# Five shared PSUM banks, one bank for the experts' first products, and no padding tile in the expert lists

### What does this kernel compute?

```python
x = L0_attn_x
for l in range(4):
    xn = _layernorm(x)
    s = attn[l](xn)      # l=0: sin(30 * QK/scale) V;  l=1: clustered + local softmax;  l=2: gated scan;  l=3: causal softmax
    g = _silu(ffn[l](xn))
    x = x + s * g
# attention of 0, 1, 3: 16 heads of 8
# ffn 0: top-2 of 8 experts, down(silu(gate(x)) * up(x)), F = 256
# ffn 1: one of 8 experts,   W2(relu(W1 x + b1)) + b2,    F = 512
# ffn 2: dense,              W2q(relu(W1q x + b1)) + b2,  F = 512, weights quantized to -1, 0, 1
# ffn 3: top-2 of 8 experts, as ffn 1
```

### What does the change do?

The kernel's PSUM becomes seven banks in one tensor beside `py`. Banks 0 to 4 are shared by the ring's items: an item of two banks takes 0 and 1 or 2 and 3, an item of one bank takes the bank given longest ago, the highest of equals, and each waits for the items that hold its banks. First products have bank 5 alone, second products bank 6. The router's ranks (`rk`) now fit in one bank. The number of tiles computed for a half falls from a multiple of four (`NTILES`: 40, 24, 40) to `FULL` (39, 23, 39 in layers 0, 1 and 3); loads and stores of rows still cover four tiles. The tiles' planned places spread over the same stretches.

```diff
+FULL = [TOP[l] * HT + NE - 1 if TOP[l] else 0 for l in range(4)]
...
-        n = NTILES[l]
+        n = FULL[l]
         firsts += [(a + (b - a) * j / n, ("fu", l, h, j)) for j in range(n)]
...
-        if kind == "fu" and j % QUAD == QUAD - 1:
+        if kind == "fu" and (j % QUAD == QUAD - 1 or j == FULL[l] - 1):
             out.append((at, ("ys", l, h, j // QUAD)))
...
+BANKS = 7
+SHARED = 5
+FIRST_OF_TWO = (0, 2)
+
+def wide(item):
+    return item[0] in ("sq", "sk", "sc", "sin", "max", "aug", "exp")
+
+def placed_in_banks():
+    given, holder, first_uses, found = [0] * BANKS, [None] * BANKS, [0] * BANKS, {}
+    for n, item in enumerate(PLAN):
+        if item[0] == "down" and item[3]:
+            if item[3] == CHUNKS - 1:
+                given[found["down", item[1], item[2], 0][0]] = n
+            continue
+        if item not in RING and item not in FIRST and item not in SECOND:
+            continue
+        if wide(item):
+            b = min(FIRST_OF_TWO, key=lambda b: (max(given[b], given[b + 1]), b))
+            mine = (b, b + 1)
+        else:
+            b = SHARED if item in FIRST else SHARED + 1 if item in SECOND else min(range(SHARED), key=lambda b: (given[b], -b))
+            mine = (b,)
+        assert max(given[m] for m in mine) < KEPT
+        first_uses[b] += 1
+        found[item] = (b, first_uses[b], sorted({holder[m] for m in mine if holder[m]}, key=lambda x: PLACES[x]))
+        for m in mine:
+            given[m], holder[m] = KEPT if item[0] == "down" else n + 1, item
+    return found
...
 def slot_of(item):
-    return (RING[item] - 1) % 2
+    return PLACED[item][0]
 def use_of(item):
-    return (RING[item] - 1) // 2 + 1
+    return PLACED[item][1]
...
-        ring = ctx.enter_context(nc.psum_tensor("ring", [P, 2, 2, 512], F32))
-        pf = ctx.enter_context(nc.psum_tensor("pf", [P, 2, 512], F32))
-        pd = ctx.enter_context(nc.psum_tensor("pd", [P, TILES, D], F32))
+        ring = ctx.enter_context(nc.psum_tensor("ring", [P, BANKS, 512], F32))
...
-                if kind in IN_RING:
-                    slot = slot_of(item)
-                    buf = ring[:, slot]
-                    if use_of(item) > 1:
-                        pe.wait_ge(used[slot], use_of(item) - 1)
+                if item in PLACED:
+                    buf = banks(item)
+                    for x_ in PLACED[item][2]:
+                        pe.wait_ge(*used_at(x_))
...
                 elif kind == "fu":
-                    if bank_use(item) > 1:
-                        pe.wait_ge(f_used[bank_of(item)], bank_use(item) - 1)
                     for c in range(4):
-                        last = mm(pf[:, bank_of(item), c * P:(c + 1) * P], wbuf[:, n % NW, c * P:(c + 1) * P],
+                        last = mm(buf[:, 0, c * P:(c + 1) * P], wbuf[:, n % NW, c * P:(c + 1) * P],
                                   xsT[:, s_, (i % QUAD) * P:(i % QUAD + 1) * P], start=True, stop=True)
```

More of the change, by code:

```diff
@@ L226, in experts @@
             second(min(t, open_[0][0] + 4 * UP_GAP) if open_[0][0] + 4 * UP_GAP < t else t)
-        n, q = (NTILES[l], j // QUAD) if kind == "fu" else (0, 0)
+        n, q = (FULL[l], j // QUAD) if kind == "fu" else (0, 0)
         if kind == "fu" and j == 0:
@@ L236, in experts @@
                 out.append((t, ("wl", l, h, j + NW - SECOND_LAG)))
-            if j % QUAD == 2 and q + 1 < n // QUAD:
+            if j % QUAD == 2 and QUAD * (q + 1) < n:
                 out.append((t + SECOND_GAP, ("tt", l, h, q + 1)))
-                if q + 2 < n // QUAD:
+                if QUAD * (q + 2) < n:
                     out.append((t + SECOND_GAP, ("xl", l, h, q + 2)))
@@ L315 @@
 SECOND = numbers(("down", "fd"))
-SUMMED = numbers(("down", "fd"), lambda x: x[0] == "fd" or x[3] == CHUNKS - 1)
 TILE_P = numbers(("sin", "exp"))
@@ L342, with last_of_quad @@
 QUAD_BEFORE, SECOND_BEFORE = {}, {}
+def last_of_quad(l, q):
+    return min(QUAD * q + QUAD, FULL[l]) - 1
 for n, (_, l_, h_, i_) in enumerate(QUAD_X):
@@ L345 @@
         _, lb, hb, ib = list(QUAD_X)[n - 2]
-        QUAD_BEFORE["tt", l_, h_, i_] = ("fu", lb, hb, QUAD * ib + QUAD - 1)
+        QUAD_BEFORE["tt", l_, h_, i_] = ("fu", lb, hb, last_of_quad(lb, ib))
 firsts = list(FIRST)
@@ L361, in passed @@
     return sum(x[0] == kind and also(x) for x in PLAN[:PLACES[item]])
+BANKS = 7
[24 more added lines that the diff above has]
+    return found
+KEPT = 10 ** 9
+PLACED = placed_in_banks()
 def slot_of(item):
-    return (RING[item] - 1) % 2
+    return PLACED[item][0]
 def use_of(item):
-    return (RING[item] - 1) // 2 + 1
-def bank_of(item):
-    return (FIRST[item] - 1) % 2
+    return PLACED[item][1]
 def hidden(item):
     return (FIRST[item] - 1) % HB
-def bank_use(item):
-    return (FIRST[item] - 1) // 2 + 1
 class Order:
@@ L549, in program @@
         ready = sem("ring_filled")
-        used = [sem(f"ring_slot{s}_used") for s in range(2)]
+        used = [sem(f"bank{s}_used") for s in range(BANKS)]
         f_ready = sem("first_product")
-        f_used = [sem(f"first_product_bank{s}_used") for s in range(2)]
         d_ready = sem("second_product")
-        d_used = sem("second_product_used")
         av_done = sem("values_summed")
@@ L602, in wait_filled, with banks @@
             eng.wait_ge(ready, RING[item])
+        def banks(item):
+            return ring[:, slot_of(item):slot_of(item) + (2 if wide(item) else 1), :]
         def used_at(item):
             return used[slot_of(item)], use_of(item)
-        def bank_used_at(item):
-            return f_used[bank_of(item)], bank_use(item)
         def quad_slot(table, item):
@@ L691, in _ @@
                     slot, use = quad_slot(QUAD_Y, item)
-                    sp.wait_ge(d_used, SUMMED["fd", l, h, QUAD * i + QUAD - 1])
+                    n = last_of_quad(l, i) % QUAD + 1
+                    sp.wait_ge(*used_at(("fd", l, h, QUAD * i + n - 1)))
                     rows = ys_d[h][i * QUAD * P:(i + 1) * QUAD * P, :].rearrange("(n p) d -> p n d", p=P)
@@ L726, in _ @@
                     if use > 1:
-                        pool.wait_ge(d_used, SUMMED[before["fd", slot]])
+                        pool.wait_ge(*used_at(before["fd", slot]))
                     before["fd", slot] = ("fd", l, h, i)
@@ L942, in _ @@
                         pe.wait_ge(gamma_sum, 2)
-                    if bank_use(item) > 1:
-                        pe.wait_ge(f_used[bank_of(item)], bank_use(item) - 1)
-                    mm(pf[:, bank_of(item), :], w12[:, i * P:(i + 1) * P], tokens_T(l, g),
+                    mm(buf[:, 0, :], w12[:, i * P:(i + 1) * P], tokens_T(l, g),
                        start=True, stop=True).then_inc(f_ready, 1)
@@ L948, in _ @@
                     up = ("up", l, g, i)
-                    pe.wait_ge(*bank_used_at(up))
-                    if i == 0:
-                        pe.wait_ge(d_used, SUMMED["down", l, g, CHUNKS - 1] - 1)
+                    pe.wait_ge(*used_at(up))
+                    buf = banks(("down", l, g, 0))
                     for j in range(TILES):
-                        last = mm(pd[:, j, :], hT[:, hidden(up), j * P:(j + 1) * P], w22[:, i, :], start=i == 0 and j == 0,
+                        last = mm(buf[:, 0, j * P:(j + 1) * P], hT[:, hidden(up), j * P:(j + 1) * P], w22[:, i, :], start=i == 0 and j == 0,
                                   stop=i == CHUNKS - 1, skip_group_check=True)
@@ L958, in _ @@
                     mm(buf[:, 0, 0:HT * NE], below[:, :], hsum[:, :, :].rearrange("p t e -> p (t e)"), start=True, stop=True)
-                    last = mm(buf[:, 1, 0:HT * NE], ones[:, :], hsum[:, :, :].rearrange("p t e -> p (t e)"), start=True, stop=True)
+                    last = mm(buf[:, 0, HT * NE:2 * HT * NE], ones[:, :], hsum[:, :, :].rearrange("p t e -> p (t e)"), start=True, stop=True)
                 elif kind == "tt":
@@ L978, in _ @@
                     up = ("fu", l, g, i)
-                    pe.wait_ge(*bank_used_at(up))
-                    if SUMMED[item] > 1:
-                        pe.wait_ge(d_used, SUMMED[item] - 1)
+                    pe.wait_ge(*used_at(up))
                     n = (TILE_W["wl", l, g, i] - 1) % NW
@@ L984, in _ @@
                     for c in range(chunks):
-                        last = mm(pd[:, 0, :], hT[:, hidden(up), c * P:(c + 1) * P], wbuf[:, n, o + c * D:o + (c + 1) * D],
+                        last = mm(buf[:, 0, 0:D], hT[:, hidden(up), c * P:(c + 1) * P], wbuf[:, n, o + c * D:o + (c + 1) * D],
                                   start=c == 0, stop=c == chunks - 1)
@@ L1012, in _ @@
                 me.turn()
-                if kind in IN_RING:
-                    buf = ring[:, slot_of(item)]
+                if item in PLACED:
+                    buf = banks(item)
                 def release(ins):
@@ L1101, in _ @@
                     act.wait_ge(d_ready, SECOND[SECOND_BEFORE[item]])
```

(27 more changed lines are left out.)

### Where does the old version spend its time?

One profiled execution on the slowest core, in us unless ns is written; L12 is line 12 of the kernel. 1 busy time (PEld: TensorE's weight loads), 2 busy tenths in 40 slices (PEclk: granted clock), 3 DMA queues, 4 the chain that ended last, 5 costly groups with the idle time before them and its releaser, 6 DMA issues.

```text
span 2070.8 us, 35338 instructions
## 1 busy us (share of the span) xinstructions
PE 1682.3 (81%) x13504; PEld 1212.3 (59%) x13588; DVE 1103.1 (53%) x2661; ACT 944.7 (46%) x1472; POOL 552.9 (27%) x598
## 2 busy tenths in 40 slices
PE   3676878765867888898989897889989859999987
PEld 2344656654645666566666555566767637666654
DVE  3665664465646655546464756544554633544354
ACT  3876555443556544243434332334445324454432
POOL 0015246334252321041111102512121271221122
PEclk8566898787878789798989896879999988999976
DMA  7002345333333221021212000132323223433311
GB/s 223 1 12 70 110 130 152 121 93 113 105 108 107 84 90 47 5 78 62 85 62 80 11 6 12 33 99 83 120 85 101 94 93 108 130 119 114 96 31 37
DMA packets 113542, 171.38 MB, mean 83 GB/s; under 512 B 13920, under 2 KB 85472, under 8 KB 113248
## 3 DMA queue, kind: packets, MB, share of 16 engines
q0 software_dynamic: 35072, 128.22, 19.7%
q1 hardware_dynamic: 78304, 40.90, 6.7%
HBM read 137.62 MB, written 31.46 MB: 82 GB/s over the span
## 4 chain that ended last, share of the span: by engine, by line
PE 50%; DVE 26%; issue 8%; ACT 6%; POOL 5%; DMA 4%; SPq 0%; DVEq 0%; POOLq 0%; ACTq 0%
PE ring L829 9%; PE pf L974 7%; PE ring L858 6%; PE py L890 6%; PE pd L985 6%; DVE probs L1470 4%; POOL sorted_x L719 3%; DVE mx L1478 3%; ACT probs L1062 2%; PE ring L803 2%; DMA wbuf<-in_we,widx 2%; DVE mx L1476 2%; PE ring L804 2%; PE ring L777 1%; PE pd L953 1%
## 5 line engine op out<-in xcount | busy, mean ns | idle before, releaser
L730 POOL DMA_INDIRECT wbuf<-in_we,widx x208 | 201.5, 969 | 754.4 <-DVE yo L1445 525.5
L1074 ACT ACTIVATE probs<-ring 128x1024 f32<-128x1024 f32 (+1 forms) x256 | 234.8, 918 | 346.2 <-PE ring L858 345.7
L974 PE MATMUL pf<-xsT,wbuf 128*128 128x128 f32 x1664 | 260.5, 307 | 51.4 <-DMA wbuf<-in_we,widx 27.6
L974 PEld LDWEIGHTS pf<-xsT,wbuf 128*128 128x128 f32 x1664 | 236.0, 217 | 75.1 <-issue 35.5
L858 PE MATMUL ring<-additive 128*128 128x256 bf16 (+2 forms) x940 | 241.4, 334 | 14.9 <-issue 14.9
L985 PE MATMUL pd<-wbuf,hT 128*128 128x128 f32 x1344 | 207.6, 297 | 32.8 <-DVE yo L1442 32.6
L1470 DVE SCALAR_TENSOR_TENSOR probs<-probs,ring 128x1024 f32<-128x1024 f32 x128 | 156.3, 1221 | 138.0 <-ACT probs L1062 136.4
L1117 ACT ACTIVATE hT<-pf,wbuf 128x128 f32<-128x128 f32 x512 | 146.3, 369 | 170.1 <-PE pf L974 169.8
L985 PEld LDWEIGHTS pd<-wbuf,hT 128*128 128x128 f32 x1344 | 185.3, 208 | 64.5 <-issue 62.6
L829 PE MATMUL ring<-qs,ks 32*128 32x256 f32 (+1 forms) x1536 | 185.0, 326 | 37.1 <-DVE probs L1470 18.7
L890 PE MATMUL py<-probs,vb 128*32 128x128 f32 (+1 forms) x3072 | 198.3, 384 | 0.5 <-ACT probs L1067 0.2
(11 more groups left out here) (213 smaller groups left out, 2557.0 us busy)
## 6 DMA issues: line engine op xcount, KB each, us to landing
xsb<-sorted_x SPq DMA_DIRECT2D x52, 256.0 KB
sorted_y<-yo SPq DMA_DIRECT2D x52, 256.0 KB, 2.3
sorted_x<-vcb SPq DMA_DIRECT2D x2, 2560.0 KB, 17.8
wbuf<-in_we,widx POOLq DMA_INDIRECT x208, 4.4
sorted_x<-xn,pos POOLq DMA_INDIRECT x160, 2.2
ybuf<-sorted_y,pos POOLq DMA_INDIRECT x160
out<-x SPq DMA_DIRECT2D x8, 256.0 KB, 3.0
probs<-in_sel SPq DMA_DIRECT2D x1, 1024.0 KB, 5.2
```

Source lines behind the costliest of these rows:

```text
L730: nc.gpsimd.indirect_dma_start(wbuf[:, slot, 0:n], None, t[f"we{l}"], bass.IndirectOffsetOnAxis(ap=widx[:, h, i:i + 1], axis=0)).then_inc( ...
L974: last = mm(pf[:, bank_of(item), c * P:(c + 1) * P], wbuf[:, n % NW, c * P:(c + 1) * P], xsT[:, s_, (i % QUAD) * P:(i % QUAD + 1) * P], st ...
L1074: release(go(probs[:, (TILE_P[item] - 1) % NB, :, 0:w], buf[:, :, 0:w], ACT.Exp, scale=SM))
```

### What were the times without the change?

| | before |
|---|---|
| median time, 3 runs | 2067.65 us |
| profiled execution, its own time | 2072.64 us |
| span of its profile | 2070.8 us |
| TensorE matmuls busy | 1682.3 us (81%) |
| VectorE busy | 1103.1 us (53%) |
| ScalarE busy | 944.7 us (46%) |
| GpSimd busy | 552.9 us (27%) |
| mean granted TensorE clock | 0.85 |
| chain that ended last | PE 50%, DVE 26%, issue 8%, ACT 6%, POOL 5%, DMA 4% |

### What happened to the run time?

The edit saved 4.0% of the run time.

| | before | after |
|---|---|---|
| median time | 2068.84 us (4 runs) | 1985.36 us (4 runs, 1979.18 to 1997.68) |
| ratio of after to before, 95% interval | | 0.9599 [0.9543, 0.9655] |
| span of the profile | 2070.8 us | 1977.0 us |
| TensorE matmuls busy | 1682.3 us | 1615.7 us |
| TensorE idle (span less busy) | 388.5 us | 361.3 us |

The kernel is 83 us faster, where the forecast of 2018 us meant 50 us. VectorE's busy time is nearly the same, in a shorter span. TensorE's idle time falls by only 27 us; its busy time falls by 67 us. The two profiles differ in the granted clock too, which by itself changes the busy time.

What follows compares the result with a forecast made beforehand. The prediction took TensorE to bound the kernel and summed 2067.65 - 12 (tiles) - 35 (ring) + 5 (single first-product bank), written as 2016 us; it forecast 2018 us, range 1975 to 2055 us.

Steps and rivals of the forecast that it cites:

- TensorE is the bound and part of its idle time ends at ring readers: Whole kernel: TensorE matmuls busy 1682.3 of 2070.8 us; much of the 388.5 us idle ends when VectorE has read a slot.
- The tiles, 12 us: Expert layers: six tiles fewer, each 1.25 us of first and 1.0 us of second product; 13.5 us, nearly all counted.
- The single bank for first products, 5 us: Expert and dense layers: a first product waits for the previous one's activation, about 1.5 us; mostly over, 5 us charged.
- The rival in which some 230 first products each stall TensorE for 0.3 us: First products: ScalarE reaches activations late behind exponentials, 69 us of stalls, time 2105 us; chance 0.06 of slower by over 0.5%.
- The ring, 35 us: PSUM ring: one-bank items pass beside two-bank ones, so scores wait for an older pair instead; 35 us gained.
- a fifth: PSUM ring: the share of an estimated 170 us of ring waits taken as gained, 35 us.
- VectorE will end many of the waits a little later instead: Ring waits: VectorE is a quarter of the chain, the reason for counting only a fifth of 170 us.

### Why the prediction had the direction and the mechanism right and the size too small

The main cause of the gain is that TensorE no longer waits, for a product of one PSUM bank, until an unrelated pair of banks has been read out, nor the other way round. Before, the products of attention, projections and routers went through a ring of two slots of two banks each, whatever their width, and each waited until the one two places earlier had been read. Keeping the new banks and tiles and putting only these old waits back took the kernel from 1985 to 2066 us (ratio to before 0.9994 [0.9962, 1.0025]).

- **TensorE is the bound and part of its idle time ends at ring readers: right.** VectorE's busy time stayed (1103.1 and 1100.0 us) and the time fell by 4%.
- **The tiles, 12 us: near at an equal clock, low in the ratio.** The six tiles left out alone gave 22 us, ratio 0.9892 [0.9850, 0.9933]. The four of nine runs at a granted clock of 0.847 to 0.850 had a median 17 us below the kernel before at the same clock; six tiles at 1.25 + 1.0 us are 13.5 us.
- **The single bank for first products, 5 us: small as said, 9 us measured.** The kernel before with one bank for them in place of two ran at 1.0044 [1.0024, 1.0064] of its time. The rival in which some 230 first products each stall TensorE for 0.3 us, 69 us in all, is refuted.
- **The ring, 35 us: this is the term that was mis-sized.** The prediction took "a fifth" of an estimated 170 us of ring waits. The new banks with the old number of tiles gave 0.9731 [0.9696, 0.9767], 56 us, already with the 9 us of the single first-product bank in it; so the sharing itself brings about 65 us. The 170 us were near (the list of the kernel before has 191 us of ring items waiting for readers of ring items); the fifth was too small, for these reasons.
  - It looked at the largest rows, pairs waiting for the maxima and for the sines, and these did not shrink (63.3 us before, 80.6 after). The gain came from a long tail of rows under 7 us that have a one-bank item on either side: 97.0 us in sum before, half of all ring waits, and 15.6 after. Sorting the list by kind of waiter and reader would have sized it from the trace before.
  - It told only of scores that wait for a one-bank item's reader, as for a router's copy (which is of 32 columns, not of four as it said). In the list the commoner case is a one-bank item that itself waits: 71.5 us (47.3 of them for a pair's reader) against 25.5. When only one-bank items waited for the place two back again, the kernel lost 53 us of the gain; the waits of scores and other pairs on top cost 29 us.
  - It looked at idle time alone. With the new banks and the old number of tiles, the same products at the same clock (0.851 against 0.850), idle time fell by 24.7 us and busy time by 31.6. An estimated 14 us of the latter are the overlap that returns where a break between two products vanishes (450 breaks before, 362 then, 0.164 us each); the rest is not explained.
- **"VectorE will end many of the waits a little later instead": right, and not enough to keep the gain down.** Waits of pairs for pairs rose from 94.1 to 123.7 us. Waits for DMA, of which the prediction did not speak, rose from 75.5 to 106.2 us. That is why 81 us of vanished waits show as 27 us less idle time.
- **The sum was added wrongly.** 2067.65 - 12 - 35 + 5 is 2026 us, not 2016; the forecast of 2018 us was 8 us nearer to the result than its own terms, by luck. Against 2026 us the miss is 40 us: 30 of them are the ring (65 against 35) and 10 the tiles (22 against 12), less 4 for the bank (9 against 5), which leaves 4 that the parts measured alone do not account for. The range, 1975 to 2055 us, held the time.

At equal clocks the parts come to 17 us for the tiles and 55 for the banks, 72 of the 83 us. The remaining 11 us may go with the clock: the four runs of the changed kernel had 0.855 to 0.863, the new banks with the old number of tiles 0.849 to 0.851, and the fewer tiles alone anything from 0.847 to 0.867. What lifts the clock isn't settled, and no run here tells a cause from chance.

On PSUM the Trainium skill says, in "Perfetto Trace Analysis", section "Matmuls", that independent matmul groups should rotate through different banks so that reading one out overlaps the next group's products. The runs agree: with the old waits put back the gain was gone (0.9994 of before). All eight banks were given out before as well, but a one-bank product held two of them, and dividing them by need was worth 56 us net.

### What carries over to other kernels?

A PSUM ring with slots for the widest item makes every narrow item a blocker for the wide ones and the reverse; count the waits of either kind before sizing a better allocation, from the whole list, as the largest rows may belong to waits that stay. Leave one bank that no wide item can use: it brought 32 to 44 of 65 us here, against a loss of 9 us for the bank taken from another stage. Expect part of each removed wait to come back at the next reader and the next transfer.

### What did the runs show of the hardware?

- With the same program, the time goes with TensorE's granted clock: the kernel before with six expert tiles fewer took 2033.44 us at 0.867 and 2063.30 us at 0.847. A difference of 1% between two kernels should be read at equal clocks.
- A group's mean mixes the clock's two levels, 1.2 and 2.4 GHz. The products of `sq` and `sk` have a mean of 343 ns after, as this line of the page says. In the kernel before the median of one was 282 ns and the longest 583 ns: in the stretch from 60 to 160 us, at a granted clock of 0.59, their median was 415 ns, and from 1900 to 2018 us, at 0.88, it was 281 ns.

```profile
L839 PE MATMUL ring<-hilo,sel 128*128 128x256 f32 x384 | 121.9, 343 | 31.1 <-DVE probs L1499 20.5
```

- Which banks TensorE wrote and which ones VectorE and ScalarE read beside it made no gain that can be seen: with the old waits put back, the new placing ran at 0.9994 of before, where the fewer tiles and the single first-product bank alone would give 0.9936.
